# Splitting and normalising moved to ScalarE and GpSimd, and a flag read earlier, in a decoder layer

**Trace summary.** One profiled execution on the slowest core, in us unless ns is written; L12 is line 12 of the kernel. 1 busy time (PEld: TensorE's weight loads), 2 busy tenths in 40 slices (PEclk: granted clock), 3 DMA queues, 4 the chain that ended last, 5 costly groups with the idle time before them and its releaser, 6 DMA issues. The chain is left out here.

```text
span 592.8 us, 8879 instructions; the slowest of 8 cores (579.2 to 592.8 us)
## 1 busy us (share of the span) xinstructions
PE 532.4 (90%) x3249; PEld 366.7 (62%) x3249; DVE 332.8 (56%) x590; ACT 288.3 (49%) x467; POOL 147.3 (25%) x179
## 2 busy tenths in 40 slices
PE   6849989788898887999999999999999999999991
PEld 5747766576666656655556555655556434788880
DVE  2344245553367773588777888877787301333335
ACT  3210465514444211257876677767776885232220
POOL 1130576866657310451000101010000000000005
PEclk9989999979998998799999999999999999999996
DMA  8562264483573172984539172754621300342101
GB/s 183 146 210 72 75 188 144 139 146 109 138 183 113 63 111 64 139 152 89 97 79 148 47 120 69 118 109 81 114 56 38 61 8 2 90 138 54 55 1 58
DMA packets 35129, 59.39 MB, mean 100 GB/s; under 512 B 9945, under 2 KB 20890, under 8 KB 35050
## 3 DMA queue, kind: packets, MB, share of 16 engines
q1 hardware_dynamic: 29466, 48.55, 37.5%
q10 hardware_dynamic: 5616, 10.23, 6.9%
HBM read 49.10 MB, written 9.19 MB: 98 GB/s over the span
## 5 line engine op out<-in xcount | busy, mean ns | idle before, releaser
L1437 ACT ACTIVATE c_prob<-c_ps_st 120x800 f32<-120x800 f32 (+1 forms) x192 | 156.5, 838 | 70.6 <-PE c_ps_st L1348 66.9
L1467 DVE TENSOR_REDUCE pmax<-c_ps_mx 128x1 f32<-128x480 f32 (+1 forms) x242 | 144.8, 651 | 39.0 <-PE c_ps_mx L121 38.6
L1362 PE MATMUL c_ps_pv<-c_prob,vaug 120*17 120x400 f32 (+1 forms) x768 | 83.2, 505 | 0.4 <-ACT c_prob L1437 0.4
L1026 POOL TENSOR_TENSOR e_cx_l<-e_cx_f,e_cx_h 128x480 fp32r<-128x480 f32 (+1 forms) x48 | 60.8, 1277 | 44.5 <-ACT e_cx_h L788 43.3
L1348 PE MATMUL c_ps_st<-c_qst,kst 128*120 128x400 f32 (+1 forms) x144 | 40.8, 375 | 1.3 <-ACT c_prob L1437 1.1
L1348 PE MATMUL c_ps_st<-qst,kst 128*120 128x400 f32 (+1 forms) x144 | 40.5, 362 | 0.0
L1348 PEld LDWEIGHTS c_ps_st<-c_qst,kst 128*120 128x120 f32 (+1 forms) x144 | 22.5, 182 | 27.6 <-ACT c_prob L1437 13.4
L1578 POOL CAST gate_h<-c_stage 128x512 fp32r<-128x512 int32 x12 | 7.4, 614 | 122.1 <-DMA c_stage<-gate 122.1
L121 PE MATMUL c_ps_mx<-kst,c_qst 96*128 96x480 f32 (+3 forms) x108 | 37.5, 399 | 0.1
L1348 PEld LDWEIGHTS c_ps_st<-qst,kst 128*120 128x120 f32 (+1 forms) x144 | 24.1, 182 | 18.1 <-issue 15.5
L981 DVE TENSOR_REDUCE pmax<-e_ps_x 128x1 f32<-128x480 f32 (+1 forms) x46 | 29.1, 654 | 8.9 <-PE e_ps_x L121 8.6
(11 more groups left out here) (226 smaller groups left out, 1101.6 us busy)
## 6 DMA issues: line engine op xcount, KB each, us to landing
e_cx_f<-ctxT SPq DMA_DIRECT2D x32, 240.0 KB, 3.2
kst<-kparts_scratch SPq DMA_DIRECT2D x36, 180.5 KB, 6.6
e_cx_f<-ctxT SPq DMA_DIRECT2D x16, 242.0 KB, 3.2
f_stage<-down SPq DMA_DIRECT2D x14, 256.0 KB, 2.7
c_stage<-gate ACTq DMA_DIRECT2D x13, 256.0 KB, 3.0
c_stage<-up ACTq DMA_DIRECT2D x13, 256.0 KB, 2.7
c_stage<-down ACTq DMA_DIRECT2D x13, 256.0 KB, 3.5
e_stage<-wqkv SPq DMA_DIRECT2D x6, 512.0 KB, 9.7
```

The lines of the kernel that those rows point to most:

```text
L1026: nc.gpsimd.tensor_tensor(cx_l[:, n % CX, 0:w], cx_f[:, n % CF, 0:w], cx_h[:, n % CX, 0:w].bitcast(F32), ALU.subtract).then_inc(cx_split, 1)
L1362: done = nc.tensor.matmul(ps_pv[32 * c:32 * c + VW, 0:REP * SEQ], vaug[0:KTN[k], b, k, GROUPS * part + c, :], prob[0:KTN[k], s % 2, c, :], ...
L1437: nc.scalar.activation(prob[0:KTN[k], s % 2, 2 * pair:2 * pair + 2, :], ps_st[0:KTN[k], pair, :, 0:REP * SEQ], ACT.Exp).then_inc(exp_done[ ...
L1467: nc.vector.reduce_max(out, scores, AX.X).then_inc(mx_read, 1)
```

**Starting point.**

| | before |
|---|---|
| time, median of 3 | 590.69 us (590.35 to 593.26) |
| profiled execution, its own time | 594.56 us |
| its span on the slowest core (core 5) | 592.8 us |
| spans of the eight cores | 579.2 to 592.8 us |
| TensorE busy | 532.4 us, 90% of the span |
| VectorE busy | 332.8 us, 56% |
| ScalarE busy | 288.3 us, 49% |
| GpSimd busy | 147.3 us, 25% |

**Task.**

```python
x = _layernorm(x + self_attention(x))
x = _layernorm(x + cross_attention(_rmsnorm(x, ln_w), ctx))   # 32 heads of 16, 8 key heads
h = silu(x @ (gate_wq * gate_scale).T) * (x @ (up_wq * up_scale).T)
x = _layernorm(x + h @ (down_wq * down_scale).T)              # integer weights, 1792 hidden
```

**Patch.** In `attend`, the high half of each turned output and each turned normalised row is copied by ScalarE; VectorE still makes the low half. The normalisation of the rows goes from VectorE to GpSimd, behind the power that it already makes, and the turn of the normalised rows goes from step 7 of a part to step 9. The flag is read by SyncE, VectorE and TensorE within `attend` (TensorE: after step 10 of the last part), and `feed_forward` branches on the values read. In `feed_forward`, GpSimd also makes a shift (minus the mean times the reciprocal deviation), and ScalarE normalises with scale and shift in place of VectorE.

```diff
-        AFTER = {2: "o_turned", 4: "proj", 6: "norm", 7: "x2_turned"}
+        AFTER = {2: "o_turned", 4: "proj", 6: "norm", 9: "x2_turned"}
...
+        def load_flag(engine, name):
+
+            engine.wait_ge(low_flag_done, 1)
+            flags[name] = engine.value_load(low_flag[0:1, 0:1], min_val=0, max_val=1)
...
                     sp.dma_start(size_row[:, :], size_scratch.rearrange("p one -> one p")).then_inc(size_in, 16)
+                    load_flag(sp, "sp")
...
                 for kind, at in parts[3]:
                     fill[kind](at)
+                if s == FLAG_AT + 1:
+                    load_flag(pe, "pe")
...
+            def high_turned(step, full, high_done, high):
+
+                act.wait_ge(full, step[1] + 1)
+                nc.scalar.copy(high, ps_mx[:, place[step] % MX, 0:CH * SEQ].rearrange("p (c q) -> p c q", c=CH)).then_inc(high_done, 1)
...
                 if k == 0 and h > 0:
                     read_output(h - 1)
+                if h % HALVES == 0 and h > 0 and AFTER.get(k) in highs:
+                    highs[AFTER[k]](h // HALVES - 1)
...
-                dve.wait_ge(full, b + 1)
-                nc.vector.tensor_copy(high, turned).then_inc(high_done, 1)
                 dve.wait_ge(high_done, b + 1)
                 nc.vector.tensor_tensor(low, turned, high.bitcast(F32), ALU.subtract).then_inc(mx_read, 1)
...
-            def norm(b):
-                dve.wait_ge(rstd_done, b + 1)
-                nc.vector.tensor_scalar(x2[:, b, :], x2[:, b, :], mv[:, 0:1], rstd[:, :], ALU.subtract, ALU.mult).then_inc(x2_done, 1)
...
+                if kind == "flag":
+                    load_flag(dve, "dve")
...
                 nc.gpsimd.tensor_tensor(rstd[:, :], ve[:, :], minus_half[:, :], ALU.pow).then_inc(rstd_done, 1)
+                pool.wait_ge(rstd_done, b + 1)
+                nc.gpsimd.tensor_scalar(x2[:, b, :], x2[:, b, :], mv[:, 0:1], rstd[:, :], ALU.subtract, ALU.mult).then_inc(x2_done, 1)
...
-            with pe.If(no_low(pe)):
+            with pe.If(flags["pe"] == 0):
...
+            for b in range(BATCH):
+                act.wait_ge(shift_done, b + 1)
+                nc.scalar.activation(y[:, b, :], y[:, b, :], ACT.Identity, scale=rstd[:, b:b + 1], bias=shift[:, b:b + 1]).then_inc(out_done, 1)
...
-                if b >= 2:
-                    norm(b - 2)
...
+                    pool.wait_ge(rstd_done, b)
+                    nc.gpsimd.tensor_scalar(shift[:, b - 1:b], mv[:, b - 1, 0:1], rstd[:, b - 1:b], -1.0, ALU.mult, ALU.mult).then_inc(shift_done, 1)
```

More of the change, by code:

```diff
@@ L1063, in _, with attend @@
                     nc.gpsimd.tensor_tensor(rrms[:, :], me[:, :], half[:, :], ALU.pow).then_inc(rrms_done, 1)
-def attend(nc, vaug, pmax, prest, kst0, kst1, qst0, qrest0, qparts, kparts, x1_in, wo, gate_in, up_in, down_in, size_scratch, x2, x2T_h, x2T_l, gate_h, up_h, low_flag, q_sent):
+def attend(nc, vaug, pmax, prest, kst0, kst1, qst0, qrest0, qparts, kparts, x1_in, wo, gate_in, up_in, down_in, size_scratch, x2, x2T_h, x2T_l, gate_h, up_h, low_flag, q_sent, flags):
     with ExitStack() as ctx:
@@ L1429, in read_output, with high_tokens, high_normed @@
                 nc.scalar.copy(oT[:, :], ps_pv[:, 0:REP * SEQ]).then_inc(pv_read, 1)
+            def high_turned(step, full, high_done, high):
+                act.wait_ge(full, step[1] + 1)
+                nc.scalar.copy(high, ps_mx[:, place[step] % MX, 0:CH * SEQ].rearrange("p (c q) -> p c q", c=CH)).then_inc(high_done, 1)
+            def high_tokens(b):
+                if b > 0:
+                    act.wait_ge(proj_full, b)
+                high_turned(("o_turned", b), oT_full, oT_high, oT_h[:, :, :])
+            def high_normed(b):
+                high_turned(("x2_turned", b), x2T_full, x2T_high, x2T_h[:, :, b * SEQ:(b + 1) * SEQ])
+            highs = {"o_turned": high_tokens, "x2_turned": high_normed}
             for s in range(STEPS):
@@ L1453, in _ @@
             read_output(PARTS - 1)
+            for kind, b in last:
+                if kind in highs:
+                    highs[kind](b)
         @block.vector
@@ L1505, in outputs, with low_turned, low_tokens, low_normed @@
                                         ALU.mult).then_inc(mx_read, 1)
-            def split_turned(step, full, high_done, high, low):
+            def low_turned(step, high_done, high, low):
                 kind, b = step
                 turned = ps_mx[:, place[step] % MX, 0:CH * SEQ].rearrange("p (c q) -> p c q", c=CH)
-                dve.wait_ge(full, b + 1)
-                nc.vector.tensor_copy(high, turned).then_inc(high_done, 1)
                 dve.wait_ge(high_done, b + 1)
                 nc.vector.tensor_tensor(low, turned, high.bitcast(F32), ALU.subtract).then_inc(mx_read, 1)
[L1516 to L1521, removed]
+            def low_tokens(b):
+                low_turned(("o_turned", b), oT_high, oT_h[:, :, :], oT_l[:, :, :])
+            def low_normed(b):
                 tokens = slice(b * SEQ, (b + 1) * SEQ)
-                split_turned(("x2_turned", b), x2T_full, x2T_high, x2T_h[:, :, tokens], x2T_l[:, :, tokens])
+                low_turned(("x2_turned", b), x2T_high, x2T_h[:, :, tokens], x2T_l[:, :, tokens])
             def residual(b):
@@ L1550, in low_parts_flag @@
                 nc.vector.tensor_scalar(low_flag[:, :], size_most[:, :], LARGE, None, ALU.is_gt).then_inc(low_flag_done, 1)
-            read = {"max": take_maximum, "turn": split_maxima, "out": outputs, "o_turned": split_tokens, "proj": residual,
-                    "norm": norm, "x2_turned": split_normed, "low": low_parts, "flag": low_parts_flag}
+            read = {"max": take_maximum, "turn": split_maxima, "out": outputs, "o_turned": low_tokens, "proj": residual,
+                    "x2_turned": low_normed, "low": low_parts, "flag": low_parts_flag}
             for kind, at in in_turn:
-                read[kind](at)
+                if kind != "norm":
+                    read[kind](at)
+                if kind == "flag":
+                    load_flag(dve, "dve")
         @block.gpsimd
@@ L1605, in _, with feed_forward @@
                     deviation(b)
-def feed_forward(nc, y, late_h, hid, x2, x2T_h, x2T_l, gate_h, up_h, low_flag, gate_in, gscale, up_in, uscale, down_in, dscale, y_out):
+def feed_forward(nc, y, late_h, hid, x2, x2T_h, x2T_l, gate_h, up_h, flags, gate_in, gscale, up_in, uscale, down_in, dscale, y_out):
     with ExitStack() as ctx:
@@ L1647, in feed_forward @@
         rstd = sb("rstd", [SEQ, BATCH], F32)
+        shift = sb("shift", [SEQ, BATCH], F32)
         minus_half = sb("minus_half", [SEQ, 1], F32)
@@ L1675, in feed_forward @@
         rstd_done = sem("rstd_done")
+        shift_done = sem("shift_done")
         out_done = sem("out_done")
@@ L1695, in feed_forward @@
         sources = dict(zip(KINDS, (gate_in, up_in, down_in)))
-        def no_low(engine):
-            return engine.value_load(low_flag[0:1, 0:1], min_val=0, max_val=1) == 0
         block = ctx.enter_context(nc.Block())
@@ L1714, in _ @@
             sp.dma_start(ds[:, :], dscale.partition_broadcast(SEQ)).then_inc(ds_in, 16)
-            with sp.If(no_low(sp)):
+            with sp.If(flags["sp"] == 0):
                 for n in range(STAGES, len(WEIGHTS)):
@@ L1830, in statistics @@
                 nc.vector.bn_aggr(mv[:, b, :], stats[:, b, :]).then_inc(mv_done, 1)
-            def norm(b):
-                dve.wait_ge(rstd_done, b + 1)
-                nc.vector.tensor_scalar(y[:, b, :], y[:, b, :], mv[:, b, 0:1], rstd[:, b:b + 1], ALU.subtract, ALU.mult).then_inc(out_done, 1)
             dve.wait_ge(scale_in, 32)
-            with dve.If(no_low(dve)):
+            with dve.If(flags["dve"] == 0):
                 tiles(False)
@@ L1841, in _ @@
             dve.wait_ge(ds_in, 16)
-            for b in range(BATCH + 2):
+            for b in range(BATCH + 1):
                 if b < BATCH:
@@ L1916, in program @@
         low_flag = sb("low_flag", [1, 1], I32)
-        attend(nc, vaug, pmax, prest, kst0, kst1, qst0, qrest0, qparts, kparts, x1, wo, gate, up, down, low, x2, x2T_h, x2T_l, gate_h, up_h, low_flag, q_sent)
-        feed_forward(nc, y_sb, late_h, hid, x2, x2T_h, x2T_l, gate_h, up_h, low_flag, gate, gscale, up, uscale, down, dscale, y)
+        flags = {}
+        attend(nc, vaug, pmax, prest, kst0, kst1, qst0, qrest0, qparts, kparts, x1, wo, gate, up, down, low, x2, x2T_h, x2T_l, gate_h, up_h, low_flag, q_sent, flags)
+        feed_forward(nc, y_sb, late_h, hid, x2, x2T_h, x2T_l, gate_h, up_h, flags, gate, gscale, up, uscale, down, dscale, y)
 def kernel(**inputs):
```

**After the run.** Run time went up by 0.92%.

The change makes the kernel slower. Its median is 600.13 us over 20 runs (lowest 593.49), against 593.12 us for the kernel before on the same chip at the same time; the ratio of the compared runs is 1.0092, with a 95% interval of 1.0066 to 1.0118. Nine thousandths of 593 us are 5.5 us. (Runs in the slower of two states that a program on all eight cores has, here four of 20 with the highest time of 641.9 us among them, are left out of every ratio; the other 16 have a median of 598.2 us.)

What follows compares the result with a forecast made beforehand. TensorE was taken to bound the attention steps, so only the serial stretch after them, the flag read and the tail counted: 0.4 + 0.8 + 0.7 = 1.9 us slower, 592.5 us, range 588.9 to 594.9 us.

Steps and rivals of the forecast that it cites:

- this step at +0.4 us: After the last attention step: the fourth batch's normalisation costs 0.1 to 0.7 us more on GpSimd than on VectorE; 0.4 taken.
- Attention counted as 0: In attend, first three batches: work taken off VectorE frees only idle time, ScalarE's copies land between exponentials; 0 us.
- The early flag at +0.8 us: Between two attention steps: TensorE's flag read has nothing queued to cover it; at most about 2.8 us, 0.8 showing.
- The copies of the high halves on ScalarE at 0: In the serial stretch after attention: the two high casts change engine at about their own price; 0 us.
- The tail at +0.7 us: End of feed_forward: GpSimd's shifts add some 1.0 us, relieved VectorE gives back about 0.3; net 0.7 us slower.
- The sum: Whole kernel: serial normalisation 0.4, flag read 0.8 and tail 0.7 make it 1.9 us slower, within half a per cent.
- The strongest slow way: Flag read, fourth normalisation and tail: 2.8 + 0.7 + 0.7 = 4.2 us slower, 594.9 us; chance of slower overall 0.24.
- flag read in full: In attend: TensorE's moved flag read shows its whole 2.8 us, the bound set by the fillers.
- two-input price: Fourth batch's normalisation: GpSimd takes it at its 1.28 us two-input pass, counted as 0.7 us slower.

**Why the prediction was wrong.**

The main cause: the fourth batch's normalisation, the only one that runs alone on the path between attention and the feed-forward products, went to GpSimd, which takes 2.08 us for it where VectorE takes 0.55. Moved alone, with nothing else of the change, it made the kernel slower by a ratio of 1.0099 (1.0043 to 1.0154); the whole change beside it measured 1.0099 (1.0050 to 1.0148). With it alone put back on VectorE, the changed kernel came down from 1.0092 to 1.0033. In the stretches of the changed kernel it is about half of what is lost: 2.5 of 4.7 us on the mean of the cores in one profiled execution, 3.1 of 5.5 in another. The prediction had this step at +0.4 us, and it is the term that was mis-sized. It holds two losses:

- The pass itself. The prediction took a price between GpSimd's cast (0.61 us) and its two-input subtraction (1.28 us), by the number of large inputs. The operation with two per-partition scalars is slower than either: 2.08 us. TensorE's idle time behind it grew from 0.6 to 2.2 us, and the way from the last output copy to the first filler from 11.75 to 13.2 us; ScalarE's two shorter copies (0.49 against 0.57 us) give back 0.2 to 0.3 of it.
- The clock, which the prediction left out. Behind the 2.2 us in which TensorE stands, the granted clock often falls: on the slowest core it is 1.00 in the 4 us that hold the idle time and 0.59 in the next 4, with the fillers mostly at 1.2 GHz in place of 2.4. Twelve filler products, whose result is not used and which were to end unseen in 2.8 us, take up to 5.3, and the real products start that much later. They took over 3.5 us on 27 of the 32 cores profiled with this idle time, and on none of 32 without it. With ten more fillers in the gap, and GpSimd's pass as long as ever, they took at most 2.9 us on all eight cores and the kernel was at 1.0033 (0.9995 to 1.0072). So on the mean core 1.0 to 1.6 us, and 1.5 to 2.4 on a core that is hit hard, belong to this.

The Trainium skill, in "GPSIMD Engine Reference", section "Key points", has the Vector engine structurally about twice as fast for elementwise work. The trace differs for this operation: 2.08 against 0.55 us, 3.8 times, and the measurement decides.

The other steps:

- Attention counted as 0, since VectorE waits there for TensorE. The direction of that argument held, VectorE's idle time of 38 us stayed, but on undisturbed cores `attend` became 1.5 to 2 us shorter: around the turn of the rows, now two steps later, two steps of a part run 0.5 us faster and one 0.4 slower. On the mean of all cores profiled this is lost again (252.7 us on 48 cores with the new `attend`, 252.6 on 16 with the old). In the last of its eight parts, the stretch from the tenth of twelve steps to the end takes 6.87 us on all 16 cores profiled without the early flag and the ScalarE copies, and 7.16 to 13.06 us on 23 of 48 cores with them. On 18 of the 23 ScalarE stands 1.1 to 4.1 us ahead of one exponential of the tenth step, where it stands 0.15 us in the kernel before, whether the flag is there or not. It waits for TensorE: the semaphore for the products of the eighth step rises 1.4 to 4.5 us behind their end on 15 of these cores, and within 0.1 us in nearly every other step. What holds TensorE up there was not settled: no run takes the copies or the early reads out by themselves.
- The early flag at +0.8 us, the part of the read that would show. TensorE's read itself takes 0.49 us and shows nowhere when the flag is there in time: the steps beside it are as long as before. Its price is the late flag: in one profiled execution it reached SBUF 16.7 to 23.4 us into the last part on the eight cores, and an undisturbed TensorE is ready for it at 19.6. On three cores of the kernels profiled the flag alone was late, at 20.5 to 20.6 us, and the last steps took 0.6 to 0.7 us longer; on those with a later flag TensorE had mostly stopped already, and the two cannot be told apart. With the early flag and the ScalarE copies in place, but the fourth batch's normalisation, the place of VectorE's last jump and the last normalisations as before, the kernel was at 0.9969 (0.9931 to 1.0006), so it is no main cause. That it returns nothing behind the last copy was right: the way to the first filler is not shorter by it.
- The copies of the high halves on ScalarE at 0: nearly right, they gain 0.2 to 0.3 us in the fourth batch's chain (nothing is left of it where waits were put into VectorE's program, which cost 0.2 us there).
- The tail at +0.7 us: the part that was counted, shift and ScalarE's pass, measured 0.83. What was not counted lies ahead of it. With 15 instructions fewer in VectorE's program ahead of its jump out of the branch, a transfer of instructions starts after the jump and not ahead of it, and the first scaled output comes 1.45 us later. Thirty waits on a met semaphore, which move no work but the jump's place, took VectorE's time from the jump to the next instruction from 2.78 to 3.05 us back to 1.42 on all eight cores. The Trainium skill, in "Runtime: NRT & Kernel Launch", section "Instruction fetch mechanics", says that a taken branch whose target is outside the window of fetched pages must wait for a fetch; the trace agrees, with the transfer starting about 1.0 us behind the jump in the changed kernel and about 0.75 ahead of it in the one before.

The sum was +1.9 us; the ratio makes it +5.5. On the mean of the cores, 1.45 for the pass, 1.0 to 1.5 for the fillers, 1.45 for the jump and 0.83 for the tail are 4.7 to 5.2, and the second measurement of the changed kernel shows 4.7 on the mean of the cores. The strongest slow way that the prediction named (flag read in full, two-input price) reached 4.2 us by other terms than those that came.

**What to carry to other kernels.**

Before a pass moves to another engine, find the one place in which it runs alone on the path, and price it there by that very operation with those operands on that engine; a count of inputs is no price. Where TensorE stands in such a place, price the products behind it at half clock as well, or fill the gap: ten filler products took that loss back here. If a change takes instructions out ahead of a jump in a program, look at the instruction behind the jump, as the order of the code alone was worth 1.45 us.

**What the runs showed of the hardware.**

- GpSimd's subtract-and-multiply with two per-partition scalars takes 2.07 to 2.09 us for 100x512 in fp32 in every one of its passes, VectorE's 0.55; GpSimd's cast of 128x512 takes 0.61 us, its subtraction of two 128x480 tiles 1.28.
- An idle time of 2.2 us between filler products was followed by half clock on 27 of 32 cores, one of 0.6 us on none of 24; the time that it costs differs from core to core, 0.9 to 2.4 us.
- VectorE's jump out of a branch takes 1.42 to 1.43 us to the next instruction on the 32 cores on which a transfer of instructions started 0.54 to 0.80 us ahead of it, and 2.78 to 3.12 us on the 32 on which the transfer started 0.98 to 1.30 us behind it.
- TensorE's semaphore for the values products rises within 0.1 us of their end in 5,826 of 5,856 steps. Where ScalarE's wait for it is called remote in the profile, it rose 1.4 to 4.5 us behind.
